# A TensorE matmul of 512 columns of zeros beside the transposes of each tile, in the logits of a mixture-attention-mixture kernel

## The chip, the cores and the metric

One NeuronCore of one Trainium2 chip. The metric is device time in microseconds of one execution of the whole program, the median of the runs. Engines are called by their names: TensorE (PE, its weight loads PEld), VectorE (DVE), ScalarE (ACT), GpSimd (POOL) and SyncE (SP).

## The reference

The input x is 8 batches of 512 tokens with 256 channels, float32. Three residual parts follow each other:

```
x = x + 0.5 * ffn(layernorm(x))        # a mixture of 8 experts, the best 2 of a token
x = x + attention(layernorm(x))        # 16 heads, causal
x = x + 0.5 * ffn(layernorm(x))        # the same mixture, with the same weights

def ffn(x):
    rn     = layernorm(x) * gamma + beta
    logits = rn @ gate_w.T                       # [tokens, 8]
    rw, sel = top_k(softmax(logits), 2)
    h = gelu(x @ w1[e].T);  y = h @ w2[e].T      # per expert e, 256 -> 512 -> 256
    return sum over the two chosen experts of rw * y
```

## The kernel before

The program has three parts, in series on every engine: `Moe` "moe1", `Attention`, `Moe` "moe2". The tokens, 4096, are NT = 32 tiles of P = 128.

A `Moe` part runs in these stages.

- *Moments and weights.* VectorE takes mean and variance of each tile as the rows come in. GpSimd makes reciprocal roots as powers: one per quarter of the tiles (line 393) and one for all tiles, `rstd2` (line 396). All the while the expert weights are read in 16 chunks of 128x1024, `staged<-in_w` (issued by ScalarE at line 334); ScalarE rounds each chunk to its high part, `w_hi` (line 357), and GpSimd subtracts it for the low part, `w_lo` (line 384). ScalarE waits for the low part of the chunk before ahead of issuing the next load, and so ahead of its next high part.
- *Logits.* VectorE normalises a tile into `xf` (line 458), four tiles to a buffer with two buffers; SyncE stores each group of four to memory (line 313). TensorE transposes the tile in two halves of 128x128 into bank t % 4 (`turn`, line 576); ScalarE copies the 128x256 result into `xt4` (`leave_psum`, line 343), also four deep; TensorE multiplies it with the gate weights, 8 columns for each half, into bank 7 (`score`, line 583; each float32 matmul with 8 columns is two instructions in the profile, so a tile has four). TensorE's own order is written out in the loop of lines 587 to 591: the scores of tile t-4, then the transposes of tile t; the scores of tile t-4 wait for ScalarE's copy of it, and the transposes for VectorE's tile. ScalarE's order is also fixed (`act_split`): from chunk 6 on, the four copies of a group of tiles stand ahead of each chunk's load and high part, so chunk 6 + g goes with tiles 4g to 4g+3. GpSimd has `rstd2` behind the low part of chunk 7.
- *Routing.* Once all scores are in (line 592), VectorE turns the logits into softmax terms (line 484 on; ScalarE's exponential `ex`, line 363, stands behind all chunks in its order), the best two experts and the place of each token in a list sorted by expert. TensorE helps with counts (lines 597 and 598, into banks 5 and 4) and with one-hot matmuls (line 610). Each step waits for the one before.
- *Expert tiles.* 72 tiles of 128 gathered rows go through two products, each float32 product as three passes of fp32r parts (`split_pass`, lines 73 to 75), with transposes between (lines 650 and 656).

The attention uses banks 0 to 7 in its own way and is over before the second `Moe` part starts. Its transposes are at lines 1266 and 1293, a bf16 matmul for the mask at line 1242.

`c.zeros` is a [128, 128] bf16 tile of zeros made once at the start by GpSimd; TensorE waits for all these constants ahead of its first work (line 568).

Of the kernel before, what the change touches and what calls it, by code (L numbers as in the profile page):

```python
# [19 lines left out]
P = 128  # L20
# [219 lines left out]
class Moe:  # L240
# [325 lines left out]
    def tensor(self, pe):  # L566
        m, c, bank, nc = self.m, self.c, self.c.bank, self.nc
        pe.wait_ge(c.const, c.CONSTS)
        pe.wait_ge(c.beta_ready, 1 + 2 * KC)
        for k in range(KC):  # L570
            nc.tensor.matmul(bank[6][:, 0:E], c.beta_rep[:, k, :], c.gw[:, k, :], start=k == 0, stop=k == KC - 1)

        def turn(t):
            pe.wait_ge(self.xf_ready, t + 1)
            for k in range(KC):
                last = nc.tensor.transpose(bank[t % 4][:, k * P:(k + 1) * P], m.xf[t // 4 % XF][:, t % 4, k * P:(k + 1) * P],  # L576
                                           c.ident[:])
            last.then_inc(self.xf_in_psum, 1)

        def score(t):  # L580
            pe.wait_ge(self.xgt_ready, t + 1)
            for k in range(KC):
                last = nc.tensor.matmul(bank[7][:, t * E:(t + 1) * E], m.xt4[t % 4][:, k * P:(k + 1) * P],  # L583
                                        c.gw_gamma[:, k, :], start=k == 0, stop=k == KC - 1)
            last.then_inc(self.scored, 1)

        for t in range(NT + 4):
            if t >= 4:
                score(t - 4)
            if t < NT:  # L590
                turn(t)
        pe.wait_ge(self.scored, NT)
        pe.sem_inc(self.logits_done, 1)

        pe.wait_ge(self.chosen_ready, 1)
        flat = m.chosen[:].rearrange("p e t -> p (e t)")
        nc.tensor.matmul(bank[5][:, 0:E * NT], c.before[:], flat, start=True, stop=True)
        nc.tensor.matmul(bank[4][:, 0:E * NT], c.ones[:], flat, start=True, stop=True).then_inc(self.ranked, 1)


        acc = bank[3][:, 0:NS]
        nc.tensor.matmul(acc, c.zeros[:, 0:P], c.zeros[:, 0:NS], start=True, stop=False)
        for t in range(NT):
            g = t // HOT_T
            if t % HOT_T == 0:
                pe.wait_ge(self.hot_ready, g + 1)
            pe.wait_ge(self.vals_ready, t + 1)
            for k in range(TOPK):
                at = t % HOT_T * TOPK + k
                last = nc.tensor.matmul(acc, m.hot[g % HOT][:, at, :], m.vals[g % HOT][:, at, :], start=False, stop=False)  # L610
            last.then_inc(self.hot_used, 1)
        nc.tensor.matmul(acc, c.zeros[:, 0:P], c.zeros[:, 0:NS], start=False, stop=True).then_inc(self.ids_done, 1)
        pe.wait_ge(self.lo_done, 2 * self.NCH)
        pe.wait_ge(self.ids_ready, 1)
        self.pe_tiles(pe)
# [810 lines left out]
```

## Time and profile before

| what | value |
|---|---|
| median of 3 runs | 1549.23 us (1548.05 to 1550.86) |
| profiled execution, its own time | 1548.85 us |
| its span, first to last instruction | 1547.1 us |
| TensorE matmul busy | 1275.5 us, 82% |
| VectorE / GpSimd / ScalarE busy | 924.8 / 774.5 / 727.7 us |
| chain that ended last, TensorE's share | 63% |
| of it the transposes and scores of the logits (lines 576 and 583) | 2% and 3% |

The span is what the rows of the profile cover; the execution's own time is 1.75 us longer. Busy shares are means over stages with different limits, so the stage of the change is read by itself: the chain of waits says which engine it goes through, the windows give the granted clock (1.00 is 2.4 GHz, 0.50 is 1.2 GHz), and the timeline gives starts. A group's duration in the timeline includes the time in which a matmul drains, while the chain of waits gives how far each group moved the end on.

### The profile page before, as it was taken

The numbers are of one execution on the slowest core, as the hardware profiler recorded it, in microseconds if no ns is written. First come the engines' busy times: TensorE is split into PE (matmuls) and PEld (weight loads), VectorE is DVE, ScalarE is ACT, GpSimd is POOL, SyncE is SP. The second block draws the span as 40 slices with busy tenths as digits, with TensorE's granted clock in tenths as the row PEclk, the third lists the DMA queues.
The fourth block names the chain that finished last, engine by engine and source line by source line (L and its number), as shares of the span: only waits on it lengthen the run. The fifth ranks groups of instructions, "written<-read, shape, count | busy, mean of one in ns | idle before, by whom it ended". The sixth has DMA issues, their size and how long they took to land.

```text
span 1547.1 us, 29960 instructions
## 1 busy us (share of the span) xinstructions
PE 1275.5 (82%) x8722; PEld 1044.8 (68%) x8723; DVE 924.8 (60%) x2309; ACT 727.7 (47%) x1870; POOL 774.5 (50%) x623
## 2 busy tenths in 40 slices
PE   2729999997268999999998999998738199999995
PEld 2718888886146777677776777676538178777774
DVE  6464444443338777878777777877565844444442
ACT  3433333333137666666667657666424233333331
POOL 7615777775014543544453444344357146666664
PEclk9999999998669999999999999999965599999998
DMA  8573444444371617070524425150045424434343
GB/s 284 162 235 60 73 75 76 72 76 77 103 157 56 137 36 156 9 157 24 135 55 109 81 79 111 54 109 2 0 146 187 122 54 64 67 62 67 64 66 45
DMA packets 103713, 143.20 MB, mean 93 GB/s; under 512 B 17520, under 2 KB 69360, under 8 KB 103664
## 3 DMA queue, kind: packets, MB, share of 16 engines
q1 hardware_dynamic: 71408, 87.46, 22.8%
q0 software_dynamic: 27648, 38.36, 15.5%
q10 hardware_dynamic: 4608, 16.78, 3.5%
q8 instruction: 25, 0.41, 0.1%
q14 instruction: 24, 0.20, 0.0%
HBM read 76.62 MB, written 65.94 MB: 92 GB/s over the span
## 4 chain that ended last, share of the span: by engine, by line
PE 63%; DVE 16%; ACT 7%; issue 6%; DMA 5%; POOL 2%; SPq 0%; ACTq 0%; POOLq 0%; DVEq 0%; PEldq 0%
PE psum L73 15%; PE psum L75 12%; PE psum L74 12%; PE psum L1293 6%; ACT p_rows L1100 5%; DVE negmax L1189 5%; PE psum L656 4%; PE psum L1305 3%; PE psum L1234 3%; PE psum L583 3%; PE psum L650 2%; PE psum L576 2%; PE psum L1242 2%; DVE p_rows L1124 1%; DMA out_rows<-y,ids 1%
## 5 line engine op out<-in xcount | busy, mean ns | idle before, releaser
L1124 POOL TENSOR_SCALAR p_rows<-p_rows,factor 128x128 f32<-128x128 f32 (+3 forms) x256 | 273.8, 1089 | 400.3 <-DVE factor L1198 400.3
L1100 ACT ACTIVATE p_rows<-psum,negmax 128x512 f32<-128x512 f32 (+3 forms) x512 | 263.7, 534 | 134.8 <-DVE negmax L1189 134.8
L680 ACT ACTIVATE h<-psum 128x512 f32<-128x512 f32 x144 | 86.1, 598 | 351.8 <-PE psum L75 351.8
L1189 DVE TENSOR_REDUCE negmax<-psum 128x1 f32<-128x512 f32 (+3 forms) x512 | 209.2, 479 | 52.6 <-PE psum L1242 52.6
L408 POOL DMA_INDIRECT xg<-moe_xf,ids x144 | 142.1, 987 | 123.4 <-DVE ids L562 67.5
L706 DVE TENSOR_TENSOR xt_lo<-psum,xt_hi 128x256 fp32r<-128x256 f32 x144 | 61.1, 425 | 222.1 <-ACT xt_hi L684 222.1
L1293 PE MATMUL psum<-ident,p_rows 128*128 128x128 f32 x1280 | 165.1, 277 | 26.3 <-ACT p_rows L1100 23.2
L1293 PEld LDWEIGHTS psum<-ident,p_rows 128*128 128x128 f32 x1280 | 146.1, 142 | 43.1 <-ACT p_rows L1100 22.6
L73 PE MATMUL psum<-w_hi,ht_lo 128*128 x576 | 173.6, 301 | 0.3
L421 POOL DMA_INDIRECT out_rows<-y,ids x72 | 114.2, 1586 | 97.8 <-DMA out_rows<-y,ids 92.7
L74 PE MATMUL psum<-w_lo,ht_hi 128*128 x576 | 160.7, 279 | 0.0
L75 PE MATMUL psum<-w_hi,ht_hi 128*128 x576 | 160.6, 279 | 0.0
L1305 PE MATMUL psum<-p_turned,v_rows 128*64 128x512 f32 (+3 forms) x1024 | 152.3, 440 | 2.3 <-DVE ctx_lo L1211 2.3
L73 PE MATMUL psum<-w_hi,xt_lo 128*128 x288 | 126.9, 441 | 25.0 <-issue 18.1
L421 POOL DMA_INDIRECT x_after_first<-y,ids x72 | 114.5, 1591 | 58.6 <-DVE expert_of L702 38.4
L1305 PEld LDWEIGHTS psum<-p_turned,v_rows 128*64 128x64 f32 x1024 | 67.9, 137 | 78.3 <-issue 60.1
L75 PE MATMUL psum<-w_hi,xt_hi 128*128 x288 | 114.8, 398 | 0.0
L74 PE MATMUL psum<-w_lo,xt_hi 128*128 x288 | 114.5, 397 | 0.0
L73 PEld LDWEIGHTS psum<-w_hi,ht_lo 128*128 128x128 f32 x576 | 108.1, 188 | 5.2 <-issue 3.2
L1207 DVE COPY p_turned<-psum 128x1280 f32<-128x1280 f32 x64 | 95.2, 1487 | 25.9 <-PE psum L1293 17.9
L1100 ACT ACTIVATION_READ_ACCUMULATOR p_rows<-psum,negmax 128x1 f32 x512 | 108.8, 213 | 0.0
L74 PEld LDWEIGHTS psum<-w_lo,ht_hi 128*128 128x128 f32 x576 | 108.6, 189 | 0.0
(163 smaller groups left out, 2802.1 us busy)
## 6 DMA issues: line engine op xcount, KB each, us to landing
staged<-in_w ACTq DMA_DIRECT2D x32, 512.0 KB, 3.7
q_rows<-q_rows_d SPq DMA_DIRECT2D x64, 192.0 KB, 8.1
k_rows<-k_rows_d SPq DMA_DIRECT2D x64, 192.0 KB, 8.7
moe_xf<-xf SPq DMA_DIRECT2D x16, 512.0 KB, 4.2
q_rows_d<-xn_or_qk SPq DMA_DIRECT2D x24, 256.0 KB
k_rows_d<-xn_or_qk SPq DMA_DIRECT2D x24, 256.0 KB
x_rows<-in_x SPq DMA_DIRECT2D x4, 1024.0 KB, 14.3
x_after_first<-x_rows SPq DMA_DIRECT2D x4, 1024.0 KB, 8.8
```

The lines of the kernel that those rows point to most:

```text
L73: nc.tensor.matmul(out, lo, rhi, start=start, stop=False)
L74: nc.tensor.matmul(out, hi, rlo, start=False, stop=False)
L75: return nc.tensor.matmul(out, hi, rhi, start=False, stop=stop)
L408: pool.indirect_dma_start(out=m.xg[j % XG][:], out_offset=None, in_=self.xf_d[:], in_offset=bass.IndirectOffsetOnAxis(ap=m.ids[:, j:j + 1] ...
L421: pool.indirect_dma_start(out=self.sums[j % len(self.sums)][:], in_=m.y[j % 2][:], in_offset=None, out_offset=bass.IndirectOffsetOnAxis(ap ...
L680: act.activation(m.h[p][:], hb[p][:], ACT.Gelu).then_inc(self.gelu_done, 1)
L1100: last = act.activation(m.rows_of(h)[:, IN_ROWS[i]:IN_ROWS[i] + (i + 1) * P], s[:, AT_QUERY[i]:AT_QUERY[i] + (i + 1) * P], ACT.Exp, bias=m ...
L1124: last = eng.tensor_scalar(m.rows_of(h)[:, cut], m.rows_of(h)[:, cut], m.factor[h % 2][:, i:i + 1], None, ALU.mult)
L1189: dve.tensor_reduce(m.negmax[:, i, h % GH:h % GH + 1], s[:, AT_QUERY[i]:AT_QUERY[i] + (i + 1) * P], AX.X, ALU.max, negate=True).then_inc(s ...
L1207: dve.tensor_copy(m.turned_of(h)[:], s[:, 0:SCORES]).then_inc(free, 1)
L1293: last = nc.tensor.transpose(s[:, key:key + P], m.rows_of(h)[:, query:query + P], c.ident[:])
L1305: pv = nc.tensor.matmul(c.bank[6][k * DV:(k + 1) * DV, j * P:T], m.v[:, j, at:at + DV], m.turned_of(2 * pair + k)[:, AT_KEY[j]:AT_KEY[j] + ...
```

## The change

In the logits' loop a helper `stream` issues one more matmul behind the transposes of each tile: the stationary operand is the 128x128 tile of zeros, the moving operand the same tile repeated four times (512 columns, bf16), the output the whole of bank 4, which nothing reads before the routing overwrites it. It is called 32 times in each of the two `Moe` parts. Nothing waits for it by a semaphore, and it raises none.

```diff
@@ -584,11 +584,16 @@
                                         c.gw_gamma[:, k, :], start=k == 0, stop=k == KC - 1)
             last.then_inc(self.scored, 1)
 
+        def stream():
+
+            nc.tensor.matmul(bank[4], c.zeros[:], c.zeros[:].unsqueeze(1).to_broadcast([P, 4, P]), start=True, stop=True)
+
         for t in range(NT + 4):
             if t >= 4:
                 score(t - 4)
             if t < NT:
                 turn(t)
+                stream()
         pe.wait_ge(self.scored, NT)
         pe.sem_inc(self.logits_done, 1)
```

## Rows read from the trace of the kernel before

**Rows 1.** The page, the span in 40 equal slices: granted TensorE clock in tenths.
```profile
PEclk9999999998669999999999999999965599999998
```

**Rows 2.** Chain of waits, first logits: start us, us on the chain, engine and line.
```profile
28.72 1.97 PE psum L576 x8
...
31.34 0.52 PE psum L576 x2
31.86 0.65 PE psum L583 x4
...
63.54 3.23 PE psum L583 x16
```

**Rows 3.** Chain of waits, second logits and the expert tiles behind them.
```profile
1163.33 0.69 PE psum L576 x2
...
1190.44 3.23 PE psum L583 x16
...
1239.75 0.43 PE psum L74
...
1242.84 0.23 PE psum L75
...
1250.36 0.22 PE psum L650 x2
```

**Rows 4.** Windows in both logits: us, busy time and instructions by engine, clock, DMA.
```profile
36.00:40.00 4.00, 4.00 (x23) 4.00 (x22) 3.59 (x5) 1.91 (x4) 3.06 (x2) 1.00 0.86 261
...
1178.00:1182.00 4.00, 4.00 (x21) 4.00 (x22) 2.05 (x5) 2.26 (x5) 2.44 (x2) 0.50 0.87 272
```

**Rows 5.** Timeline of TensorE in the attention: eight 128-column bf16 matmuls.
```profile
446.00 1.04 PE L1242 MATMUL psum<-hide_keys,ident_b 128*128 128x128 bf16 x8
```

**Rows 6.** Timeline of GpSimd, first logits: start us, us, line, operation, releaser.
```profile
39.25 5.47 POOL L396 TENSOR_TENSOR rstd<-var_eps,minus_half 128x32 f32<-128x32 f32 x1
44.69 2.34 POOL L384 TENSOR_TENSOR w_lo<-staged,w_hi 128x1024 fp32r<-128x1024 f32 x1
48.59 2.35 POOL L384 TENSOR_TENSOR w_lo<-staged,w_hi 128x1024 fp32r<-128x1024 f32 x1 [1.55 <-ACT w_hi L357]
...
65.10 7.13 POOL L384 TENSOR_TENSOR w_lo<-staged,w_hi 128x1024 fp32r<-128x1024 f32 x3 [2.35 <-ACT w_hi L357]
```

**Rows 7.** Timeline of ScalarE, first logits: weight splits and the exponential behind them.
```profile
47.45 1.06 ACT L357 ACTIVATE w_hi<-staged 128x1024 fp32r<-128x1024 f32 x1 [2.26 <-POOL w_lo L384]
...
67.10 1.06 ACT L357 ACTIVATE w_hi<-staged 128x1024 fp32r<-128x1024 f32 x1 [1.13 <-DMA staged<-in_w]
70.13 0.42 ACT L363 ACTIVATE ex<-logits 128x256 f32<-128x256 f32 x1 [1.97 <-DVEq L490]
```

**Rows 8.** Windows where the clock changed in the attention, columns as in rows 4.
```profile
413.00:415.00 2.00, 1.86 (x5) 0.94 (x3) 0.00 (x0) 0.11 (x1) 0.00 (x0) 0.50 0.00 0
415.00:417.00 2.00, 0.73 (x3) 0.65 (x4) 0.69 (x1) 0.49 (x1) 0.00 (x0) 0.96 0.00 0
...
896.00:899.00 3.00, 1.31 (x10) 1.07 (x10) 2.96 (x10) 3.00 (x12) 0.00 (x0) 1.00 0.00 0
899.00:900.00 1.00, 0.32 (x2) 0.33 (x3) 1.00 (x2) 0.70 (x4) 0.00 (x0) 0.92 0.00 0
900.00:903.00 3.00, 3.00 (x15) 2.95 (x14) 2.37 (x4) 1.23 (x3) 0.67 (x2) 0.50 0.00 0
903.00:904.00 1.00, 1.00 (x5) 0.82 (x4) 0.00 (x0) 1.00 (x1) 1.00 (x2) 0.87 0.00 0
```

**Rows 9.** Timeline of TensorE ahead of the rise at 903.3 us.
```profile
900.48 2.34 PE L1293 MATMUL psum<-ident,p_rows 128*128 128x128 f32 x10
902.47 0.78 PE L73 MATMUL psum<-xnt_hi,attention_w_lo 128*128 128x512 f32 x1
```

**Rows 10.** Timeline of VectorE, the first eight tiles of the first logits.
```profile
28.27 2.66 DVE L458 TENSOR_SCALAR xf<-x_rows,mv,rstd 128x256 f32<-128x256 f32 x8
```

**Rows 11.** Timeline of TensorE, opening of the second logits.
```profile
1150.84 1.97 PE L576 MATMUL psum<-ident,xf 128*128 128x128 f32 x8 [18.91 <-DVE xf L458]
...
1156.39 1.02 PE L583 MATMUL psum<-gw_gamma,xt 128*128 128x8 f32 x4 [3.58 <-ACT xt L343]
```

## The prediction

> **What bounds the kernel now.** I read the slices of the page first, then the chain of waits in both places where the logits are made, then the granted clock there, then what paces the other engines beside them. The change touches only the logits of the two mixture stages, about 28.7 to 66.8 us and 1150.8 to 1193.7 us of the span. The slices show a full TensorE clock nearly everywhere but in a dip before the attention and another around the second logits [rows 1]. The chain of waits in the first logits is TensorE alone: two transposes 0.52 us, four short score instructions 0.65 us, over and over, so one tile of 128 tokens costs 1.17 us; four tiles of transposes open it, sixteen score instructions close it [rows 2]. It has the same two steps in the second logits: from tile 9's transposes at 1163.33 to the closing scores at 1190.44 lie 27.11 us; 22 tiles and one late first pair would be 26.5, so some 0.6 us there is waiting [rows 3].
>
> The granted clock reads 0.50 in the second logits and 1.00 in the first [rows 4]. The 1.00 is not to be believed: both run the same tile in the same 1.17 us. Behind the second logits a 512-column pass costs 0.43 us at the lower level and 0.23 us once the clock has risen, and two transposes 0.22 us [rows 3], against 0.52 here. So both logits run at 1.2 GHz, although TensorE is busy in every microsecond of these rows. Any gain must come from lifting this clock; otherwise the added columns are pure load on the engine that bounds.
>
> **The change part by part.** Removed: nothing. Moved: nothing. No wait, semaphore or DMA is added. Bank 4 is otherwise written only after the logits. Added: 32 times in each of two stages, one weight load of zeros and one bf16 matmul of 512 columns, behind the transposes of a tile and ahead of the next scores.
>
> *Price of one stream at the lower clock.* No row has a 512-column bf16 matmul. Eight 128-column bf16 matmuls take 1.04 us at this level [rows 5], about 0.12 each once the tail of one (near 0.2) is set apart, so 0.43 to 0.48 for four times the columns; the 512-column pass gives 0.43 [rows 3]. Its weight load can lie under the transposes, and the next score's under the stream, so I bound the addition by 0.32 (one short load of about 0.1 hidden in return) and 0.53 (one exposed) and take 0.43, the pass it is nearest to. A tile then costs 1.60 us.
>
> *At the full clock.* Transposes 0.22 [rows 3], stream 0.23, scores between 0.33 (halved) and 0.65 (not shortened): 0.78 to 1.10 us. I take 0.8.
>
> *What is next behind TensorE.* GpSimd and ScalarE split the expert weights meanwhile, and ScalarE does the tiles' copies out of the banks between its splits, in a fixed order. GpSimd starts a low part every 3.9 us (44.69, 48.59), and before these it computes one power for 5.47 us [rows 6]. ScalarE's split behind that power starts at 47.45 having waited for GpSimd [rows 7], and only behind it come the copies of tiles 16 to 19, from 48.5 us. TensorE cannot turn tile 20 before tile 16 is copied. Today it reaches that point just then, so the power is hidden. A faster TensorE would stand idle there for several microseconds. Behind it, the chain runs 3.9 us per four tiles anyhow: from 44.69 five steps reach 64.2, and the trace has 65.10 [rows 6]. So a full clock has only about 0.9 us to give there and part of the closing scores, 3.23 us [rows 2]. The softmax's exponential at 70.13 cannot come before the last weight split, which waits for its transfer and ends at 68.2 [rows 7]; drawn 0.9 us forward that is 67.3, so the ceiling is 2.8 us per stage. A slip elsewhere may eat all of it; I take 1.5 us.
>
> *Does the clock rise?* At 415.1 it rose behind a train of six 512-column passes back to back [rows 8]. At 903.3 it rose after three microseconds of transposes back to back, with a pass only in the last half microsecond [rows 8, 9]. In the logits it never rose, where two transposes alternate with score instructions that hold the engine and stream 8 columns each. With the change, tiles 0 to 3 have no scores between: eight transposes and four streams make 3.4 us without a gap, much like what stood ahead of the rise at 903.3. The vectors feed that at 0.33 us a tile [rows 10]. So I expect a rise near 32 us. From tile 4 on, a low-clock tile has 0.85 us of transposes and streams and then 0.65 us or more of scores; that is nearer to the trains than the logits of today, but broken every tile.
>
> The Trainium skill (TensorE: Matmul & The Clock Gate, PE-mode transpose) says that the full clock does not engage for transposes; by it the opening would not lift the clock and the time would be that of rival 1, 1574.0. The rise at 903.3 behind transposes speaks against the rule.
>
> *First logits.* With the clock up near 32 us, TensorE does tiles 4 to 19 at 0.8 to 1.0 us and is out of work near 44 us. It waits for the copies until about 49 us, and in such a gap the clock fell elsewhere: it was going down inside 899 to 900 us, behind only 1.31 us of work in three [rows 8]. Then twelve tiles remain at 1.60 and four tiles of scores, 2.6 us, from 49.5: 49.5 + 19.2 + 2.6 = 71.3, where the scores end at 66.8 now (63.54 + 3.23). **+4.5 us.**
>
> *Second logits.* TensorE starts at 1150.84, but ScalarE, still at weights, delivers its first copy only at 1156.39, after TensorE stood idle 3.58 us [rows 11]. The four opening streams (1.7 us) fit in that gap and cost nothing; were it gone they would cost 1.7. A rise gained in the opening is lost in the rest of the gap. The other 28 tiles add 28 x 0.43 = 12.0; about 0.9 us of waits (0.6 above, 0.2 at the restart at 1163.33) are swallowed. **+11.1 us.** With 0.32 or 0.53 a stream, the sum of both stages moves by about -4 or +4.
>
> Behind each logits everything waits for them, so the delay reaches the end whole. TensorE is idle behind either while VectorE begins the routing, so no clock level is carried over.
>
> Sum: 4.5 + 11.1 = +15.6 us. The profiled execution took 1548.85 us with a span of 1547.1, and is 0.4 us under the median of the runs, 1549.23. Forecast on the median: **1564.8 us** (own range 1560 to 1570).
>
> **The rivals.**
> 1. *The clock never rises.* For it: it stayed low through both logits with a busy engine. Against: rows 8 and 9. All 32 streams of the first stage count, 13.7, and 11.1 in the second: +24.8, 1574.0 us, or 1578 with 0.53 a stream.
> 2. *The clock rises in steady running too, in both stages* (the other side). The place is tiles 4 to 31; the price is decided by whether the broken pattern of stream, transposes and scores lifts the clock within a few microseconds and again after the idle stretch behind GpSimd's power. If so the streams vanish behind ScalarE's and GpSimd's 3.9 us per four tiles, and at most 2.8 us a stage comes back, likely 1.5: 1549.2 - 3 = 1546.2, at best 1543.6. For it: much more is streamed per tile than before. Against: the scores remain between. The Trainium skill (TensorE: Matmul & The Clock Gate, Why this matters for your kernels) promises the full clock to an engine kept continuously busy; by that rule, taken at its word, today's logits would be at full clock already and the change would save nothing by the clock, which rows 3 and 4 deny.
> 3. *It rises and is lost on another tile* (an earlier stall, or only in one part of the stage): between the forecast and its neighbours, 1552 to 1570.
> 4. *The stream is dropped or costs nothing.* Nothing in the diff allows it, since TensorE keeps order and both operands exist; it would be 1549, and is within rival 3's remainder.
>
> **How the numbers follow.** Forecast 0.40, rival 1 0.25, rival 2 0.20, rivals 3 and 4 together 0.15. The range takes in rival 2's likely value and rival 1 with its bound half used: 1545 to 1576. About 0.2% (3.1 us) is what a measurement of this kernel can tell from no change. Rival 2 lies on that edge, so its 0.20 is split in halves; a little of rivals 3 and 4 falls within the edge. Faster 0.11, same 0.12, slower 0.77.
>
> **What the profile afterwards would show.** The stream as a row of its own, 64 times. Right: starts of a tile's transposes 1.60 us apart in the second logits with the clock at 0.50; in the first, tiles 4 to 19 under 1.1 us apart, then a gap of about 5 us ending near 49 with a copy as releaser, then 1.60 us apart; the first logits end 4.5 us later, the second's own stretch 11 us longer. Wrong: a clock of 1.00 through 1165 to 1190 (rival 2), or 1.60 us from tile 4 on in the first stage (rival 1). A tile of 1.5 or 1.7 at the low clock would mis-size only the stream's price. Behind the logits every row should stand at its old distance.

## The result, and the profile after

The changed kernel took 1567.7 us in the median of 4 executions (1565.24 to 1575.36), the kernel before beside it 1549.55 us (1548.05 to 1550.86): ratio 1.0126, 95% interval 1.009 to 1.0162. Forecast were 1564.8 us and 1545 to 1576. The profiled execution took 1567.16 us with a span of 1565.3.

The chain of waits in the first logits of the changed kernel, columns as in [rows 2]:

```profile
31.83 0.43 PE psum L589
32.25 0.45 PE psum L583 x4
32.70 0.27 PE psum L576 x2
32.98 0.21 PE psum L589
33.19 0.34 PE psum L583 x4
...
39.63 5.44 POOL rstd L396
45.07 2.32 POOL w_lo L384
...
48.75 0.37 ACT xt L343
...
49.17 0.82 PE psum L583 x4
49.99 0.52 PE psum L576 x2
50.51 0.43 PE psum L589
50.94 0.65 PE psum L583 x4
...
68.54 3.23 PE psum L583 x16
...
74.70 0.43 ACT ex L363
```

Read the us column downwards. The fourth opening stream (L589) costs 0.43, the next one 0.21: the clock rose inside the first scores, between 32.3 and 32.7 us, which cost 0.45 where they cost 0.65 at the lower level. From there a tile takes 0.83 us (transposes 0.27, stream 0.21, scores 0.34). The chain leaves TensorE for GpSimd's power (L396) and comes back over ScalarE's copy at 48.75. From there a tile costs 0.52 + 0.43 + 0.65 = 1.60 us. The timeline of TensorE shows the hole between the last stream in front of it and the first scores behind it (in brackets the idle time and who ended it):

```profile
45.28 0.38 PE L589 MATMUL psum<-zeros 128*128 128x512 bf16 x1
49.17 0.82 PE L583 MATMUL psum<-gw_gamma,xt 128*128 128x8 f32 x4 [3.51 <-ACT xt L343]
```

and the windows show the clock in and behind it, and in the second logits (columns as in [rows 4]):

```profile
46.00:48.00 2.00, 0.00 (x0) 0.00 (x0) 1.81 (x3) 0.21 (x1) 1.38 (x1) 1.00 0.09 28
48.00:50.00 2.00, 0.83 (x5) 0.83 (x6) 2.00 (x5) 1.94 (x5) 1.08 (x1) 0.85 0.79 207
52.00:68.00 16.00, 16.00 (x72) 14.48 (x71) 1.38 (x4) 6.93 (x14) 7.04 (x3) 0.50 0.55 166
1164.00:1206.00 42.00, 42.00 (x185) 37.96 (x185) 12.54 (x26) 17.52 (x34) 24.23 (x10) 0.50 0.55 175
```

The clock goes down between 48 and 50 us, just as TensorE gets work again. The second logits are at 0.50 throughout. Their opening, in the timeline of TensorE, answers to [rows 11]: the four streams lie ahead of the wait for ScalarE's first copy, which shrinks from 3.58 to 1.88 us:

```profile
1156.83 0.69 PE L576 MATMUL psum<-ident,xf 128*128 128x128 f32 x2 [18.93 <-DVE xf L458]
1157.31 0.63 PE L589 MATMUL psum<-zeros 128*128 128x512 bf16 x1
...
1162.39 1.02 PE L583 MATMUL psum<-gw_gamma,xt 128*128 128x8 f32 x4 [1.88 <-ACT xt L343]
```

One reading tells executions apart that were not profiled. The page's row of granted clock, in the profiled execution of the changed kernel and in another one (e11 below) whose clock did not rise in the first logits:

```profile
PEclk9659999999579999999999999998955599999998
PEclk9999999999559999999999999999965589999998
```

The column reads 1.00 from the start until the first fall on record, whatever the true level. In the changed kernel that fall comes at about 49.4 us, and the column stays at 0.50 until about 124.5 us. These 75 us at half take 0.024 off the mean over the span: 0.909 in the first, 0.933 in the second. The mean is on record for every execution. In the 84 executions beside and within the experiments below that have no opening streams in the first logits (the kernel before, e2, e4 and e5) it lies between 0.929 and 0.941. In the kernels with one stream, whole or half, behind each opening tile it is either 0.904 to 0.918 (39 executions) or 0.932 to 0.940 (12). I read the first group as executions whose clock rose in the first logits and fell again; the eight that were profiled agree, each on its side. For e8 and e9 the mean does not separate.

One measure serves for all kernels below: the time from the first transposes of a stage's logits to its exponential (line 363), in the profiled execution. In us:

| kernel | first stage | second stage |
|---|---|---|
| before | 41.41 | 46.19 |
| changed | 46.12 | 56.88 |
| changed, the other execution profiled (e11) | 54.63 | 56.89 |
| e1, streams in the first stage alone | 46.40 | 46.21 |
| e2, streams in the second stage alone | 41.41 | 56.89 |
| e3, behind tiles 0 to 3 alone | 43.12 | 46.26 |
| e12, the same kernel as e3 | 43.10 | 46.20 |
| e4, behind tiles 4 to 31 alone | 52.93 | 56.89 |
| e5, before, tangent for the power | 41.41 | 45.64 |
| e6, changed, tangent for the power | 35.62 | 56.89 |
| e7, changed, hole filled | 38.94 | 56.88 |
| e8, two streams a tile | 40.10 | 43.48 |
| e9, two streams, tangent | 39.05 | 40.36 |
| e10, half a stream | 43.58 | 51.13 |

Each row is one execution. The change costs 46.12 - 41.41 = 4.7 us and 56.88 - 46.19 = 10.7 us, together 15.4 of the 18.3 us by which the two profiled executions differ.

### The profile page after: what moved, and what is told of

It reads as the page before. It is cut to its first block, busy times and chain, and to the rows that moved or that the text cites. A ratio compares the mean times of both kernels' runs of the same rounds, so it can differ in the third digit from the quotient of the medians.

```text
span 1565.3 us, 30088 instructions
## 1 busy us (share of the span) xinstructions
PE 1295.7 (83%) x8786; PEld 1053.0 (67%) x8787; DVE 922.2 (59%) x2309; ACT 728.4 (47%) x1870; POOL 773.9 (49%) x623
## 3 DMA queue, kind: packets, MB, share of 16 engines
q0 software_dynamic: 27648, 38.36, 15.4%
## 4 chain that ended last, share of the span: by engine, by line
PE 64%; DVE 15%; issue 6%; ACT 6%; DMA 5%; POOL 3%; SPq 0%; ACTq 0%; POOLq 0%; DVEq 0%; PEldq 0%
PE psum L73 15%; PE psum L75 12%; PE psum L74 12%; PE psum L1298 6%; DVE negmax L1194 5%; ACT p_rows L1105 4%; PE psum L1310 4%; PE psum L661 4%; PE psum L1239 3%; PE psum L583 2%; PE psum L655 2%; PE psum L1247 2%; PE psum L576 2%; DVE p_rows L1129 1%; DMA out_rows<-y,ids 1%
## 5 line engine op out<-in xcount | busy, mean ns | idle before, releaser
L1298 PE MATMUL psum<-ident,p_rows 128*128 128x128 f32 x1280 | 164.8, 277 | 24.3 <-ACT p_rows L1105 21.3
L1310 PE MATMUL psum<-p_turned,v_rows 128*64 128x512 f32 (+3 forms) x1024 | 155.7, 447 | 2.3 <-DVE ctx_lo L1216 2.3
L384 POOL TENSOR_TENSOR w_lo<-staged,w_hi 128x1024 fp32r<-128x1024 f32 x32 | 75.6, 2368 | 73.9 <-ACT w_hi L357 73.9
L1116 ACT ACTIVATE p_turned<-psum 128x1280 f32<-128x1280 f32 x64 | 79.4, 1241 | 64.4 <-PE psum L1298 64.3
```

The lines of the kernel that those rows point to most:

```text
L1298: last = nc.tensor.transpose(s[:, key:key + P], m.rows_of(h)[:, query:query + P], c.ident[:])
L1310: pv = nc.tensor.matmul(c.bank[6][k * DV:(k + 1) * DV, j * P:T], m.v[:, j, at:at + DV], m.turned_of(2 * pair + k)[:, AT_KEY[j]:AT_KEY[j] + ...
```

## The experiments

### The two stages apart: e1 and e2

```diff
                 turn(t)
-                stream()
+                if self.tag == "moe1":
+                    stream()
```

(e2 has "moe2".)

> The stream stays in the first stage's logits alone. My theory (gapless opening lifts the clock, the wait for the copies behind GpSimd's power loses it, 12 tiles run at 1.60 us): +4.5 to +5 us over the kernel before in most executions, about 1554, and about +13.7 in an execution whose clock never rises. Rival (the clock's gain and loss have nothing to do with it, a stream costs 0.43 us on every tile): +13.7 us always. The second logits stay as before, 27.1 us from tile 9's transposes to the closing scores.

> The stream stays in the second stage's logits alone. My theory: clock 0.50 throughout them, 1.60 us a tile, +11.1 us over the kernel before, about 1560.6, with little scatter between executions because no opening lifts the clock. With e1 the two parts add up to the whole of +15 to +18. Rival (the surplus over my sum, some 2.5 us, is made in the second stage by the streams): +13 to +14 here.

Measured: e1 1556.42 us (12 executions, 1552.85 to 1565.22), e2 1561.06 us (5, 1559.78 to 1562.10), against 1550.58 us: ratios 1.0042 (1.0027 to 1.0056) and 1.0063 (1.005 to 1.0076). That is +5.8 and +10.5, the sizes of the forecast's two terms, +4.5 and +11.1. The rivals' +13.7 and +13 to +14 are out for the medians. e2 scatters over 2.3 us, e1 over 12.4. Eleven of e1's twelve have a mean clock of 0.906 to 0.918, so the clock rose in them; the twelfth, 0.933, is the slowest, 1565.22 us, 14.6 above the kernel before, as the forecast for an execution without a rise has it (13.7). The eleven still spread from 1552.85 to 1560.90 us, and no run shows why.

### Opening and steady streams apart: e3, e12 and e4

```diff
                 turn(t)
-                stream()
+                if t < 4:
+                    stream()
```

(e4 has `t >= 4`.)

> Streams only behind tiles 0 to 3 of both stages. My theory: the first stage's clock still rises near 32 us, for the gapless opening is all there. If transposes and scores alone hold it, tiles run at about 0.6 us until TensorE waits for copies before 49 us, and end at 66 us, so -1 to 0 us over before; if they do not hold it, it falls back within a few tiles and the sum is 0 to +1.7. Rival (steady streaming, not the opening, lifted the clock): no rise at all, +1.7 us. The second stage costs nothing in each.

> A second look at the kernel with streams behind tiles 0 to 3 alone, whose first look showed no rise of the clock in the first logits. Theory (the opening lifts the clock in some executions only): tile time of the first logits about 0.6 us for at least a few tiles if this execution is one of them, 1.17 throughout if not. Rival (an opening without streams behind it never lifts it): 1.17 us throughout.

> Streams only behind tiles 4 to 31 of both stages. My theory: the clock never rises in either, every tile at 1.60 us, +12.0 us in the first and +11.1 us in the second, about +23, 1572.5 us. Rival (steady streaming lifts the clock in the first stage as well): tiles 4 to 19 at 0.83 us and about +3 + 11 = +14, 1564 us.

e4 took 1571.91 us (4 executions, 1569.79 to 1572.99) against 1550.58, ratio 1.0132 (1.0117 to 1.0147): no execution was near the rival's 1564, its profile has 1.60 us a tile in both stages, and the mean clock of all four is 0.932 to 0.936. Without the four opening streams the clock did not rise. The cost was +21.3 us where about +23 was worked out; the two stretches of the profile give 11.5 and 10.7.

e3 took 1551.88 us (11 executions, 1548.36 to 1555.48), ratio 1.0003 (0.9993 to 1.0013). In both profiled executions, e3's and e12's, the clock did not rise: 1.17 us a tile throughout, and the opening cost its full 1.7 us (43.12 against 41.41). That is the rival's outcome, but not that of most executions. Their mean clock is 0.934 and above in four of e3's eleven, the profiled one among them, and 0.905 to 0.912 in the other seven, a range that no kernel without the opening streams entered. So the opening is needed (e4), and in seven of twelve executions it was enough, as far as the mean clock tells; none of the seven was profiled, so how long their clock stayed up without streams behind is not shown.

### What loses the clock, and what it is worth: e5, e6 and e7

In e5 (the kernel before) and e6 (the changed kernel):

```diff
-        pool.tensor_tensor(m.rstd2[:], m.var2[:], c.minus_half[:], ALU.pow).then_inc(self.rstd_ready, 1)
+        pool.tensor_scalar(m.rstd2[:], m.var2[:], -0.5, 1.5, ALU.mult, ALU.add).then_inc(self.rstd_ready, 1)
```

In e7 (the changed kernel):

```diff
         for t in range(NT + 4):
+            if t == 20 and self.tag == "moe1":
+                for _ in range(18):
+                    stream()
             if t >= 4:
                 score(t - 4)
```

> The kernel before, with the 5.5 us power of GpSimd at line 396 replaced by its tangent, 1.5 - v/2, in both stages (v is the variance of rows that are already normalised, 1 within about 1e-5, so the result stands). My theory (TensorE at 1.17 us a tile hides the power today): -1 to 0 us, the small waits of the second stage. Rival (the power bounds the logits already): -5 us or more.

> The changed kernel with the same tangent in place of the power. My theory: the wait of TensorE near 45 to 49 us goes, with it the fall of the clock; the first logits run on at 0.83 us a tile or GpSimd's and ScalarE's 3.9 us per four, and the exponential comes near 64 us instead of 74.7; the second logits stay at 1.60 us a tile. About -11 us against the changed kernel, 1557, in executions whose clock rises; 1574 where it doesn't. Rival (the fall near 48 us is not caused by the wait): clock falls anyway, and only the 4 us of wait go, -4 us or less.

> The changed kernel, with 18 more streams in the first stage ahead of the scores of tile 16, so that TensorE is busy while it waits for the copies (18 x 0.22 = 3.9 us at full clock). My theory: the clock stays up, the 12 tiles behind run at full clock and the first logits end near 63 us instead of 71.8; the exponential is held to 67.4 us by the last weight split, so -6 to -7 us against the changed kernel, about 1561. Rival (the 12 slow tiles have another cause): the clock falls as before, and the time stays within 1 us of the changed kernel's.

e5: 1550.22 against 1550.10 us, ratio 0.9999 (0.9989 to 1.0009). At 1.17 us a tile the power is hidden in the kernel before.

e7: 1560.09 us (6 executions, 1556.81 to 1572.92), ratio 1.0087 (1.0056 to 1.0118), as forecast (about 1561). Adding 18 more matmuls of zeros to the changed kernel made it some 7 us faster. The timeline of TensorE has the hole filled, and behind it tiles at the full clock's 0.83 us (line numbers are one higher in e7):

```profile
45.88 4.26 PE L590 MATMUL psum<-zeros 128*128 128x512 bf16 x19
...
50.34 0.42 PE L577 MATMUL psum<-ident,xf 128*128 128x128 f32 x2
...
51.17 0.41 PE L577 MATMUL psum<-ident,xf 128*128 128x128 f32 x2
...
60.91 2.23 PE L584 MATMUL psum<-gw_gamma,xt 128*128 128x8 f32 x16 [0.31 <-ACT xt L344]
```

The timeline of ScalarE shows who bounds now:

```profile
55.63 1.06 ACT L358 ACTIVATE w_hi<-staged 128x1024 fp32r<-128x1024 f32 x1 [1.75 <-POOL w_lo L385]
56.59 1.19 ACT L344 ACTIVATE xt<-psum 128x256 f32<-128x256 f32 x4
...
59.53 1.06 ACT L358 ACTIVATE w_hi<-staged 128x1024 fp32r<-128x1024 f32 x1 [1.75 <-POOL w_lo L385]
...
66.49 1.06 ACT L358 ACTIVATE w_hi<-staged 128x1024 fp32r<-128x1024 f32 x1 [1.07 <-DMA staged<-in_w]
67.46 0.40 ACT L364 ACTIVATE ex<-logits 128x256 f32<-128x256 f32 x1
```

The splits come every 3.9 us, each behind GpSimd's low part, the four copies run unbroken between them, and the exponential starts the moment the last split ends, at 67.46 where 67.4 was worked out. So the fall of the clock comes from the hole: fill it, and the twelve tiles behind are fast. The executions that were not profiled point the same way: the mean clock of all six is 0.914 to 0.917, above the 0.905 to 0.911 of the changed kernel's seven with a rise, as a later fall gives. This is a hint only, since e1's executions, with the hole, reach 0.918. And two of the six took 1568.97 and 1572.92 us, which nothing here explains.

e6's profiled execution did what the theory said: exponential at 64.14 us (64 forecast), time 1556.46 (1557 forecast). Its median did not: 1564.73 us (6 executions, 1556.46 to 1575.36), ratio 1.0104 (1.0079 to 1.0128). The highest is one without a rise (1574 forecast; mean clock 0.933). Four lie between 1561 and 1566, which I did not forecast. Their mean clocks, 0.904 to 0.912, say that the clock rose in them as well; only one execution was profiled, so where these lost 5 to 9 us, and whether the clock fell within the logits though the power was gone, stays open.

### The size of the stream: e8 and e10

```diff
                 turn(t)
                 stream()
+                stream()
```

```diff
-            nc.tensor.matmul(bank[4], c.zeros[:], c.zeros[:].unsqueeze(1).to_broadcast([P, 4, P]), start=True, stop=True)
+            nc.tensor.matmul(bank[4][:, 0:2 * P], c.zeros[:], c.zeros[:].unsqueeze(1).to_broadcast([P, 2, P]), start=True, stop=True)
```

> Two streams a tile instead of one in both stages. My theory: first stage at full clock near 1.04 us a tile, no long wait at 45 us, so no fall, and it ends about 2 us earlier than in the kernel before; the second stage stays at the low clock, 2.03 us a tile, 28 x 0.85 - 0.9 = +23. Sum +21, 1571.5 us. Rival (a denser steady pattern lifts the clock behind the opening): second stage at about 1.04 us a tile as well, its cost near 0, sum -3 to 0, 1548.

> One stream of 256 columns a tile instead of 512, both stages. Theory (cost by columns, 0.21 us at the low clock): second stage 28 x 0.21 - 0.9 = +5.1; first stage +6.8 where the clock never rises and about +2 where it does, which should be rarer with a shorter opening; sum +7 to +12, 1557 to 1562. Rival (an instruction costs, not its columns): the same as with 512 columns, +15 to +25.

e10: 1558.82 us (6 executions), ratio 1.0065 (1.0049 to 1.008), in the forecast 1557 to 1562. Its second stage costs 51.13 - 46.19 = 4.9 us, where 5.1 was worked out: a stream costs by its columns. In its first logits, with an opening a quarter shorter, the clock did rise in the profiled execution. By the mean clock it rose in three of the six (0.907 to 0.911, 1556.05 to 1557.44 us) and not in the others (0.932 to 0.934, 1560.19 to 1561.91 us): rarer than behind the whole stream, as expected, though six executions are few, and the two groups lie some 4 us apart.

e8 went the rival's way: 1549.86 us (12 executions, 1547.84 to 1559.12), ratio 1.0002 (0.9989 to 1.0015). Twice the added work costs nothing, where once costs 18 us. The timeline of TensorE in its second logits:

```profile
1159.85 1.06 PE L589 MATMUL psum<-zeros 128*128 128x512 bf16 x2
1160.70 0.63 PE L576 MATMUL psum<-ident,xf 128*128 128x128 f32 x2
1161.13 0.72 PE L589 MATMUL psum<-zeros 128*128 128x512 bf16 x2
1162.37 0.61 PE L583 MATMUL psum<-gw_gamma,xt 128*128 128x8 f32 x4 [0.52 <-ACT xt L343]
1162.84 0.42 PE L576 MATMUL psum<-ident,xf 128*128 128x128 f32 x2
1163.09 0.59 PE L589 MATMUL psum<-zeros 128*128 128x512 bf16 x2
...
1167.71 0.51 PE L583 MATMUL psum<-gw_gamma,xt 128*128 128x8 f32 x4
1169.35 0.44 PE L576 MATMUL psum<-ident,xf 128*128 128x128 f32 x2 [1.13 <-DVE xf L458]
```

and two windows of it:

```profile
1157.00:1160.00 3.00, 3.00 (x11) 1.87 (x11) 3.00 (x6) 1.06 (x1) 3.00 (x2) 0.50 0.73 230
1162.00:1194.00 32.00, 29.17 (x221) 24.54 (x221) 17.07 (x27) 16.06 (x39) 24.27 (x11) 1.00 0.76 234
```

The longer opening leaves a hole of only 0.52 us ahead of the first scores instead of 1.88, and the clock, raised at the end of that opening (its last two streams take 0.72 us, the two before them 1.06), stays at 1.00 for the whole stage at 1.05 us a tile, over further short holes such as 1.13 us. Three things differ from one stream a tile here: the longer opening, the shorter first hole and the fuller steady pattern. No run separates them. The chain of waits in the same logits no longer holds TensorE:

```profile
1172.47 5.43 POOL rstd L396
...
1195.93 3.37 DMA staged<-in_w
...
1199.33 1.06 ACT w_hi L357
1200.38 0.32 ACT ex L363
```

### Two streams and no power: e9

e8's and e5's edits together.

> Two streams a tile, and GpSimd's power at line 396 replaced by its tangent 1.5 - v/2, as in the run with that change alone. Theory as it stands after the last runs (two streams keep the clock up in both stages, and what bounds them then is the chain of weight splits with the 5.4 us power in it): first exponential near 64.2 us instead of 68.8 (-4.6), second stage -5.4, so about 1540, which would beat the kernel before by 10 us. Rival (some other wait bounds the logits at full clock, as the rows' transfers or VectorE): within 2 us of the run with two streams, 1548 to 1550.

Measured 1543.38 us (12 executions, 1541.06 to 1549.80) against 1549.20 us, ratio 0.9967 (0.9954 to 0.9980): faster than the kernel before and than e8, if by 0.3% only. The size was missed: 1540 was expected. The second stage gained 3.1 us over e8 (40.36 against 43.48), not 5.4, and in the first the exponential came at 67.56, not 64.2. TensorE is on the chain again there, at 1.05 us a tile to its last transposes, and behind them only the last chunk's transfer, 3.40 us, and its split:

```profile
35.92 0.43 PE psum L589 x2
36.35 0.34 PE psum L583 x4
36.69 0.27 PE psum L576 x2
36.97 0.43 PE psum L589 x2
...
63.17 3.40 DMA staged<-in_w
...
66.60 1.06 ACT w_hi L357
```

The tangent is worth nothing at the low clock (e5) and some 6 us with two streams, behind a lifted one (e9 against e8).

### The spread of the changed kernel: e11

> The changed kernel itself once more, for its spread. Theory: two groups of executions by whether the opening of the first stage lifts the clock, near 1565 to 1569 and near 1573 to 1576, the lower one more often. Rival (one group with even scatter): times fill the range between.

Five executions: 1562.05, 1564.15, 1566.42, 1568.15 and 1572.44 us; with the four above, seven of nine lie between 1562 and 1568.3, and 1572.44 and 1575.36 apart from them. The profiled one was that of 1572.44. Its chain of waits in the first logits, where the opening is the same as above:

```profile
31.75 0.43 PE psum L589
32.17 0.66 PE psum L583 x4
32.83 0.52 PE psum L576 x2
33.35 0.43 PE psum L589
...
76.97 3.23 PE psum L583 x16
...
83.13 0.42 ACT ex L363
```

The same program, the same opening, and no rise: 1.60 us a tile from the start, 54.63 - 41.41 = 13.2 us more than before in this stage. This is the forecast's first rival, 1574.0, seen as a single execution. The times fall in two groups by that: the mean clock is 0.933 in 1572.44 and 1575.36, and 0.905 to 0.911 in the seven others, though these are 6 us wide. What decides between the two outcomes is not shown.

## Why the prediction held, point by point

- *Both logits run at the low clock.* Right, and the 1.00 that the column shows for the first was rightly not believed. In e11 it reads 1.00 from 34 to 80 us while each stream costs 0.43.
- *A stream costs 0.43 us at the low clock.* Right: 1.60 us a tile. At the full clock it measured 0.21 (0.23 taken), and a tile 0.83 (0.8 taken).
- *The opening lifts the clock near 32 us.* It did, between 32.3 and 32.7, and e4 shows that the opening is needed. But it is no certainty for each execution: e11's did not, nor did five of twelve in e3 and e12. The prediction made the two outcomes rivals; they are both outcomes of one program, and the median is that of the commoner, seven of nine. That it would be the commoner was a chance in the prediction, not worked out.
- *TensorE runs dry behind the power and the clock falls.* The hole ended at 49.17 (49 forecast) but was 3.5 us long where about 5 was expected. The scores ended at 71.77 (71.3 forecast); the sum put the closing scores at 2.6 us, where [rows 2] has 3.23 and 3.23 was measured, and a start taken 0.3 us too late gave part of this back. e7 shows the cause by filling the hole.
- *Second logits: nothing for the opening, 28 streams, less 0.9 us of waits.* 11.1 forecast, 10.7 measured in the profile, 10.5 by e2's median. e3's 46.26 against 46.19 confirms the opening's price of nothing. The step that a rise gained there would be lost in the rest of the gap was not put to the test: in the profile no rise was gained, the clock reads 0.50 from 1156 to 1164.
- *First logits: +4.5.* 4.7 in the profile, 5.8 by e1's median, in which one execution of twelve has no rise; the scatter of the others is unexplained.
- *The sum.* 15.6 forecast, 15.4 found in the two stretches, 18.2 by the medians and 17.2 in e11's. The rest lies in unchanged code. From the first transposes of the first logits to those of the second there are 1122.1 us before and 1128.3 after, so 1.4 us more than the first logits explain; but e2, unchanged up to there, has 1124.4. So single executions differ there by that much, and what part of the last 2 us belongs to the change is not settled.
- *Rival 2, the clock rising in steady running,* did not come with one stream a tile. With two, e8 shows the full clock kept through both stages. Its likely price, 3 us below the kernel before, did not come: 1549.86 against 1550.10.
- *Rival 1.* Its 1574.0 is met by the two executions without a rise, 1572.44 and 1575.36. Its upper figure is mis-added: 60 streams at 0.53 less 0.9 us are 30.9, which gives 1580 and not 1578.

The rule of the Trainium skill (TensorE: Matmul & The Clock Gate, Why this matters for your kernels) that continuous work gives the full clock is not borne out by e11, where TensorE is busy in 46.00 of the 46 us from 34 to 80 and each stream still costs 0.43.

## What to carry to other kernels

Filler on an engine that bounds is paid in full unless it lifts that engine's clock, and then the question is how long the clock stays up: look for the first wait behind it, here 3.5 us for an engine three steps away, and price the work behind the wait at the low clock. Half a remedy can be the worst choice: none, one and two streams a tile gave 1549, 1567 and 1550 us. And when an engine gets faster, list what is hidden behind it today, such as the power here, which is free before the change and worth some 6 us once two streams keep the clock up.

## What the runs showed of the hardware that was not expected

- One program has executions with and without the rise, behind the same opening (at 32.3 to 32.7 us in the one, not up to the end of the logits in the other), and they differ by 8.5 us in that stage.
- The column of the granted clock reads 1.00 from the start of the span up to the first fall on record, also where the spacing of the streams is that of 1.2 GHz (0.43 us, e11 and the changed kernel's opening). The mean clock is misleading for the same reason: 0.933 for the execution of 1572.44 us, 0.909 for the faster one of 1567.16. Read as above, it still tells which executions had a rise.
- A weight load of zeros and a 512-column bf16 matmul put between transposes and scores moved a tile on by 0.43 us at the lower level (1.60 against 1.17), and one of 256 columns by 0.21: the cost goes by the columns. At the full clock the 512 columns took 0.21.
